# Expert phase of a fused attention and mixture-of-experts kernel: transposes four pairs ahead, sixteen row buffers

**Profile.** One profiled execution on the slowest core, in us unless ns is written; L12 is line 12 of the kernel. 1 busy time (PEld: TensorE's weight loads), 2 busy tenths in 40 slices (PEclk: granted clock), 3 DMA queues, 4 the chain that ended last, 5 costly groups with the idle time before them and its releaser, 6 DMA issues.

```text
span 1502.5 us, 44246 instructions
## 1 busy us (share of the span) xinstructions
PE 1464.5 (97%) x14149; PEld 1272.6 (85%) x14150; DVE 1229.8 (82%) x5089; ACT 1013.7 (67%) x3145; POOL 360.0 (24%) x507
## 2 busy tenths in 40 slices
PE   8999999999999999999999999999999999977997
PEld 7888888888888888888888888888888888855775
DVE  5888888888888888888988888888889888865664
ACT  5767667667677676676676676776766766733664
POOL 3112212221121122222211211222222111113777
PEclk9999999999999999999999999999999999998999
DMA  8653001000000000010000000000000000004662
GB/s 289 129 151 115 29 21 29 29 22 29 29 22 22 29 29 29 21 29 29 24 27 29 22 25 25 29 29 22 28 29 27 24 29 15 15 15 131 203 187 54
DMA packets 70403, 77.76 MB, mean 52 GB/s; under 512 B 11351, under 2 KB 64221, under 8 KB 70369
## 3 DMA queue, kind: packets, MB, share of 16 engines
q1 hardware_dynamic: 62546, 60.37, 14.3%
q0 software_dynamic: 7680, 16.93, 3.1%
q10 hardware_dynamic: 144, 0.03, 0.0%
HBM read 47.61 MB, written 33.88 MB: 54 GB/s over the span
## 4 chain that ended last, share of the span: by engine, by line
PE 93%; DVE 3%; ACT 1%; DMA 1%; POOL 1%; issue 1%; SPq 0%; POOLq 0%; DVEq 0%
PE psR L513 37%; PE psS L583 14%; PE psO L649 12%; PE psR L545 12%; PE psR L628 6%; PE psS L1468 3%; PE psR L504 2%; PE psR L1458 2%; PE psR L555 2%; PE psR L1455 1%; PE psR L1446 1%; PE psO L1446 1%; DMA lists<-stg,lrow 0%; DVE Sm L1101 0%; ACT Sm L788 0%
## 5 line engine op out<-in xcount | busy, mean ns | idle before, releaser
L788 ACT ACTIVATE Sm<-Sm,mneg 128x128 f32<-128x128 f32 (+1 forms) x1024 | 453.7, 457 | 153.4 <-DVE mneg L1086 153.4
L1086 DVE CUSTOM_DVE_ANT_0 Sm<-psS,MK 128x128 f32<-128x128 f32 (+1 forms) x1024 | 303.3, 352 | 4.0 <-PE psS L583 1.4
L781 ACT ACTIVATE PT<-psR 128x512 f32<-128x512 f32 x384 | 201.6, 597 | 133.9 <-PE psR L628 130.2
L583 PE MATMUL psS<-KT,QT 64*128 64x128 f32 (+1 forms) x2048 | 250.7, 355 | 5.4 <-DVE V L763 2.4
L788 ACT ACTIVATION_READ_ACCUMULATOR Sm<-Sm,mneg 128x1 f32 x1024 | 205.8, 201 | 0.0
L649 PE MATMUL psO<-PT,V 128*64 128x256 f32 (+1 forms) x2048 | 196.0, 334 | 0.6 <-DVE OT_lo L1106 0.3
L1101 DVE SCALAR_TENSOR_TENSOR Sm<-Sm,halve,rinv 128x512 f32<-128x512 f32 x256 | 191.4, 748 | 0.0
L583 PEld LDWEIGHTS psS<-KT,QT 64*128 64x128 f32 x2048 | 148.2, 187 | 30.7 <-issue 7.2
L649 PEld LDWEIGHTS psO<-PT,V 128*64 128x64 f32 x2048 | 127.5, 137 | 48.9 <-issue 0.8
L628 PEld LDWEIGHTS psR<-ident,Sm 64*128 64x128 f32 x3072 | 143.9, 139 | 21.0 <-DVE Sm L1101 2.5
L1092 DVE RECIPROCAL rinv<-rsum 128x4 f32<-128x4 f32 x256 | 44.0, 172 | 133.6 <-ACT Sm L788 130.3
(11 more groups left out here) (156 smaller groups left out, 3131.9 us busy)
## 6 DMA issues: line engine op xcount, KB each, us to landing
lists<-pad SPq DMA_DIRECT2D x8, 1560.0 KB, 10.3
XS<-lists SPq DMA_DIRECT2D x48, 260.0 KB, 2.9
x_in<-in_x SPq DMA_DIRECT2D x32, 256.0 KB, 3.1
ctx_in<-in_ctx SPq DMA_DIRECT2D x32, 256.0 KB, 2.7
xr<-in_x SPq DMA_DIRECT2D x32, 256.0 KB, 2.6
W2R<-in_L_ffn_weights SPq DMA_DIRECT2D x1, 2048.0 KB
out<-Y,tok POOLq DMA_INDIRECT x96
W2R<-in_L_xattn_Wv SPq DMA_DIRECT2D x2, 512.0 KB, 9.2
```

The source lines that it names most:

```text
L583: last = nc.tensor.matmul(psS[:, 2 * i + side, o:o + (it + 1) * P], QT[rows, p, it * P:(it + 1) * P], KT[rows, p, 0:(it + 1) * P], start=T ...
L781: nc.scalar.activation(PT[:, s % 2, 512 * k:512 * k + 512], psR[:, k, :], ACT.Copy).then_inc(s_pt, 1)
L788: nc.scalar.activation(v, v, ACT.Exp, bias=mneg[:, s % 2, k:k + 1], scale=-1.0, accum_out=rsum[:, s % 2, k:k + 1]).then_inc(s_exp, 1)
L1086: nc.vector.tensor_tensor_reduce(out=Sm[:, 2 * (s % 2) + i, side, cols], in0=psS[:, 2 * i + side, cols], in1=MK[:, cols], scale=-SCALE, sc ...
```

**Timings so far.**

| what | value |
|---|---|
| median of 3 runs | 1506.31 us (1503.67 to 1506.47) |
| the profiled execution's own time | 1504.26 us |
| span of the profile | 1502.5 us |
| TensorE matmul busy in the span | 1464.5 us (97%) |
| VectorE / ScalarE / GpSimd busy in the span | 82% / 67% / 24% |
| 1420 to 1445 us (expert phase): TensorE / VectorE / ScalarE / GpSimd busy | 25.00 / 16.17 / 16.20 / 18.61 us |
| mean granted TensorE clock | 0.991 |

**Computes.**

```python
x = x + attention(layernorm(x), ctx, ctx, Wq, Wk, Wv, Wo, bo, mask)      # 16 heads of 64, causal

def ffn(x):                                    # x: 8192 tokens x 256, after a layernorm
    routed_idx = argmax(x @ router_w.T + router_b, axis=-1)
    def expert_mlp(w1, b1, w2, b2):            # w1 256 x 64, w2 64 x 256, for each of 32 experts
        return relu(relu(x @ w1 + b1) @ w2 + b2)
    y_all = vmap(expert_mlp)(weights1, bias1, weights2, bias2)
    return y_all[routed_idx, arange(8192)]

x = x + ffn(layernorm(x))
```

**Patch.** The expert phase's schedule is made deeper. TensorE does `turn` four pairs and `hid` two pairs ahead of `y_of` (two and one before), and its prologue has four `turn` and two `hid` ahead of the loop. The second layer's results of a pair now fill one bank of PSUM instead of two halves of two banks, so that four pairs have a bank, and `hid` alternates between two halves of each of its two banks. ScalarE's order follows: in a turn it does `xht(u+4)`, `hidden(u+2)`, `w1_copy(u+4)`. VectorE normalises six pairs ahead of its add (three before). The loop bodies hold 16 pairs instead of 8, so there are 3 instead of 6 rounds, with 16 buffers each of XS, Y and tok; the other buffers stay at 8 (`W`).

```diff
-    U = 8
+    U = 16
+    W = 8
...
-        psY = [psS[:, 0:2, :], psS[:, 2:4, :]]
+        psY = [psS[:, n, :] for n in range(4)]
...
+        def slot(u):
+            return slice(P * (u // 2 % 2), P * (u // 2 % 2) + P)
...
-                AHEAD = 3
-                for u in range(U):
-                    last = nc.vector.memset(HT[u][HID:HID + 1, :, :], 1.0)
+                AHEAD = 6
+                for u in range(W):
+                    last = nc.vector.memset(HT[u % W][HID:HID + 1, :, :], 1.0)
...
-                for u in range(2):
+                for u in range(4):
                     w1_copy(0, u)
                     xht(0, u)
+                    if u > 0 and u < 3:
+                        hidden(0, u - 1)
 
                 def pairs_of(i, more):
                     for u in range(U):
-                        hidden(i, u)
-                        for f in (w1_copy, xht):
-                            if u + 2 < U:
-                                f(i, u + 2)
+                        for f, ahead in ((xht, 4), (hidden, 2), (w1_copy, 4)):
+                            if u + ahead < U:
+                                f(i, u + ahead)
                             elif more:
-                                f(i + 1, u + 2 - U)
+                                f(i + 1, u + ahead - U)
...
                     if free:
-                        pe.wait_ge(s_h, U * i + u - 1)
-                    nc.tensor.matmul(psH[u % 2][:, P:3 * P], ident[:], W1R[:, 0:2, 0:P], start=True, stop=True)
+                        pe.wait_ge(s_h, U * i + u - 3)
+                    nc.tensor.matmul(psH[u % 2][:, 2 * P:4 * P], ident[:], W1R[:, 0:2, 0:P], start=True, stop=True)
...
                     if free:
-                        pe.wait_ge(s_y, U * i + u - 1)
+                        pe.wait_ge(s_y, U * i + u - 3)
...
-                turn(0, 0, False)
-                turn(0, 1, False)
-                hid(0, 0, False)
+                for u in range(4):
+                    turn(0, u, u >= 2)
+                    if u > 0 and u < 3:
+                        hid(0, u - 1, False)
 
                 def pairs_of(i, first, more):
                     for u in range(U):
-                        if u + 2 < U:
-                            turn(i, u + 2)
-                        elif more:
-                            turn(i + 1, u + 2 - U)
-                        if u + 1 < U:
-                            hid(i, u + 1, not first or u + 1 >= 2)
-                        elif more:
-                            hid(i + 1, u + 1 - U)
-                        y_of(i, u, not first or u >= 2)
+                        for f, ahead, depth in ((turn, 4, 2), (hid, 2, 4), (y_of, 0, 4)):
+                            if u + ahead < U:
+                                f(i, u + ahead, not first or u + ahead >= depth)
+                            elif more:
+                                f(i + 1, u + ahead - U)
```

More of the change, by code:

```diff
@@ L1266, in attention_moe @@
         XS = [kept(f"XS{u}", [P, 2, ROW]) for u in range(U)]
[L1267 to L1270, removed]
+        XH = [kept(f"XH{u}", [P, 2, D]) for u in range(W)]
+        W1 = [kept(f"W1_{u}", [P, 2, KD * HID]) for u in range(W)]
+        XHT = [kept(f"XHT{u}", [P, 2, KD, P]) for u in range(W)]
+        HT = [kept(f"HT{u}", [HID + 1, 2, P]) for u in range(W)]
         Y = [kept(f"Y{u}", [P, 2, D]) for u in range(U)]
@@ L1346, in norm_pair @@
                     for t in range(2):
-                        last = nc.vector.tensor_scalar(XH[u][:, t, :], XS[u][:, t, 0:D], XS[u][:, t, D:D + 1],
+                        last = nc.vector.tensor_scalar(XH[u % W][:, t, :], XS[u][:, t, 0:D], XS[u][:, t, D:D + 1],
                                                        XS[u][:, t, D + 1:D + 2], ALU.subtract, ALU.mult)
@@ L1356, in add_pair @@
                     dve.wait_ge(s_y_pe, U * i + u + 1)
-                    nc.vector.scalar_tensor_tensor(out=Y[u][:], in0=psY[u % 2][:, :, 0:D], scalar=0.0,
+                    nc.vector.scalar_tensor_tensor(out=Y[u][:], in0=psY[u % 4].rearrange("p (t d) -> p t d", t=2), scalar=0.0,
                                                    in1=XS[u][:, :, 0:D], op0=ALU.max, op1=ALU.add).then_inc(s_y, 1)
@@ L1361, in w1_copy @@
                     e, = experts(dve, U * i + u, 1, 1)
-                    nc.vector.tensor_copy(W1[u][:, 1, :], W1R[:, bass.ds(e, 1), :].rearrange("p a c -> p (a c)")
+                    nc.vector.tensor_copy(W1[u % W][:, 1, :], W1R[:, bass.ds(e, 1), :].rearrange("p a c -> p (a c)")
                                           ).then_inc(s_w1[1], 1)
-                AHEAD = 3
-                for u in range(U):
-                    last = nc.vector.memset(HT[u][HID:HID + 1, :, :], 1.0)
+                AHEAD = 6
+                for u in range(W):
+                    last = nc.vector.memset(HT[u % W][HID:HID + 1, :, :], 1.0)
                 last.then_inc(s_ht1, 1)
@@ L1398, in w1_copy @@
                     e, = experts(act, U * i + u, 0, 1)
-                    nc.scalar.activation(W1[u][:, 0, :], W1R[:, bass.ds(e, 1), :].rearrange("p a c -> p (a c)"), ACT.Copy
+                    nc.scalar.activation(W1[u % W][:, 0, :], W1R[:, bass.ds(e, 1), :].rearrange("p a c -> p (a c)"), ACT.Copy
                                          ).then_inc(s_w1[0], 1)
@@ L1403, in xht @@
                     act.wait_ge(s_xh_pe, U * i + u + 1)
-                    nc.scalar.activation(XHT[u][:].rearrange("p t c q -> p (t c q)"), psXT[u % 2][:, 0:2 * KD * P], ACT.Copy
+                    nc.scalar.activation(XHT[u % W][:].rearrange("p t c q -> p (t c q)"), psXT[u % 2][:, 0:2 * KD * P], ACT.Copy
                                          ).then_inc(s_xht, 1)
@@ L1410, in hidden @@
                     for t in range(2):
-                        last = nc.scalar.activation(HT[u][0:HID, t, :], psH[u % 2][half(t), 0:P], ACT.Relu,
+                        last = nc.scalar.activation(HT[u % W][0:HID, t, :], psH[u % 2][half(t), slot(u)], ACT.Relu,
                                                     bias=B1T[half(t), bass.ds(e[t], 1)])
                     last.then_inc(s_h, 1)
-                for u in range(2):
+                for u in range(4):
                     w1_copy(0, u)
                     xht(0, u)
+                    if u > 0 and u < 3:
+                        hidden(0, u - 1)
                 def pairs_of(i, more):
                     for u in range(U):
-                        hidden(i, u)
-                        for f in (w1_copy, xht):
-                            if u + 2 < U:
-                                f(i, u + 2)
+                        for f, ahead in ((xht, 4), (hidden, 2), (w1_copy, 4)):
+                            if u + ahead < U:
+                                f(i, u + ahead)
                             elif more:
-                                f(i + 1, u + 2 - U)
+                                f(i + 1, u + ahead - U)
                 with act.Fori(0, NP // U - 1) as i:
@@ L1442, in turn @@
                     for t in range(2):
-                        xh = XH[u][:, t, :].rearrange("p (d c) -> p c d", c=KD)
+                        xh = XH[u % W][:, t, :].rearrange("p (d c) -> p c d", c=KD)
                         for c in range(KD):
@@ L1453, in hid @@
                     if free:
-                        pe.wait_ge(s_h, U * i + u - 1)
-                    nc.tensor.matmul(psH[u % 2][:, P:3 * P], ident[:], W1R[:, 0:2, 0:P], start=True, stop=True)
+                        pe.wait_ge(s_h, U * i + u - 3)
+                    nc.tensor.matmul(psH[u % 2][:, 2 * P:4 * P], ident[:], W1R[:, 0:2, 0:P], start=True, stop=True)
                     for c in range(KD):
                         for t in range(2):
-                            last = nc.tensor.matmul(psH[u % 2][half(t), 0:P], W1[u][:, t, c * HID:(c + 1) * HID], XHT[u][:, t, c, :],
+                            last = nc.tensor.matmul(psH[u % 2][half(t), slot(u)], W1[u % W][:, t, c * HID:(c + 1) * HID], XHT[u % W][:, t, c, :],
                                                     start=(c == 0), stop=(c == KD - 1))
@@ L1464, in y_of @@
                     if free:
-                        pe.wait_ge(s_y, U * i + u - 1)
+                        pe.wait_ge(s_y, U * i + u - 3)
                     pe.wait_ge(s_h, U * i + u + 1)
                     for t in range(2):
-                        last = nc.tensor.matmul(psY[u % 2][:, t, 0:D], HT[u][:, t, :],
+                        last = nc.tensor.matmul(psY[u % 4][:, t * D:t * D + D], HT[u % W][:, t, :],
                                                 W2R[0:HID + 1, bass.ds(e[t], 1), :].rearrange("p a d -> p (a d)"),
```

**Outcome.** The edit hardly moved the run time (+0.2%).

The kernel became slower by 0.2%: 1508.91 us against 1504.86 us (medians of 28 runs each), ratio 1.002 with a 95% interval of 1.0014 to 1.0026, that is 2.1 to 3.9 us. The ratio is nearer to that of the means, which lie 3.07 us apart; the medians lie 4.05 us apart. The forecast was 1508.0 us, that is 1506.3 us (the median of three runs) and a sum of +1.6 us.

The account below looks back on a forecast made before the run. The prediction took GpSimd's chain of 96 scatters to set the end, with TensorE's pair as long at 2.55 us. A 2.1 us later start less 0.5 us saved gave +1.6 us: 1508.0 us expected, range 1504.5 to 1511.0 us.

Parts of the forecast that it names:

- a sum of +1.6 us: Expert phase: a start 2.1 us later, less 0.5 us saved in the loop, gives +1.6 us for the kernel.
- a larger loss: Whole kernel: slower by over 0.2%, chance 0.15; sixteen loads and longer code could add another 3 us, giving 1511 us.
- No gain in the steady state: Expert phase's pairs: TensorE has no data wait worth naming in its 2.55 us pair, so the steady state gains nothing.
- GpSimd sets the end: Expert phase's end: GpSimd's chain of 96 scatters, 974 ns each, would set it even if TensorE had waits to remove.
- The later start: Ahead of the first second layer: two more transposes, about 0.47 us each, and a 1.11 us first layer delay scatters 2.1 us.
- TensorE's delay: Phase start: TensorE's 2.1 us outweighs VectorE's three more pairs, about 1 us each, against its 2.36 us idle.
- The half microsecond to be saved in the loop: GpSimd's scatter chain: three loop rounds instead of six may save 0.5 us of its 1.8 us of small waits.

**Why the forecast held, and which of its terms did not.**

**The main cause.** The kernel got slower because its output scatters start later, and nothing else on the end's path changed. GpSimd's chain of 96 indirect DMAs, 974 ns each and 0.30 us between them (once 0.9 us), runs without a wait from the first result to the end. From VectorE's first result of the phase, the first Y, to the end of the span it is 126.4 us before and after. TensorE now does two more pairs' transposes and one more pair's first layer before the first second layer: 6.41 us from the first transposes to it, against 4.93 us in the profile before and 4.23 to 4.45 us in two other kernels with the old order, where the second pair had less to wait for. With the old order put back and all the rest of the change kept, the kernel took 0.9994 (0.9985 to 1.0003) of before; with the new order and the row buffers and loop bodies of before 1.0011 (1.0002 to 1.0020); with the old order and 2.1 us of useless matmuls ahead of its first second layer 1.0014 (1.0005 to 1.0024). The change as made took 1.0020 (1.0014 to 1.0026) in the first comparison, 28 runs of each, and 1.0011 (1.0002 to 1.0020) in a second one on the same chip as the kernel with the useless matmuls.

**The forecast's number: in its range, and near the middle by luck.** The forecast added 1.6 us to 1506.3 us, the median of three runs of the kernel before. Over 28 runs that kernel took 1504.86 us, so that the same sum from there gives 1506.5 us, 2.4 us below the 1508.91 us measured. The sum of +1.6 us lies below the interval of the first comparison (2.1 to 3.9 us) and inside that of the second (0.3 to 3.0 us). The forecast gave 0.80 to a change within 0.2% and 0.15 to a larger loss; the measured ratio of 1.0020 stands on that line, with an interval to both sides, and the two medians are 0.27% apart.

**No gain in the steady state: right.** The forecast said that TensorE has no data wait in its pair of 2.55 us, so that a deeper order has nothing to remove. It is 2.55 to 2.56 us after, and still 2.55 us in either order when GpSimd has only half of the scatters to do. The buffers, banks and lookahead made room that nobody waited for.

**GpSimd sets the end: right, though the page hides it.** The chain that ended last put 93% of the span of before on TensorE and hardly any on GpSimd, and the changed kernel's goes, in the expert phase, over GpSimd (39%) and issue (60%). Both engines have almost the same pace there, 2.55 us a pair on TensorE and 2.56 us on GpSimd, so the chain can follow either. The flip says nothing of the time: with the old order in 16-pair loop bodies the page's chain is the changed kernel's, with the new order in 8-pair bodies it is that of before, and the times go the other way round. What tells the engines apart is a taken-away half: with 48 scatters the way from the first Y to the end fell from 126.4 to 122.3 us, in the old order. The trace of before shows it too: a pair's first scatter starts 0.82 us behind the end of its Y for the first pair, 1.01 us for the 24th, 1.97 us for the 46th and 3.80 us for the last. The Trainium skill, page "DMA: Bandwidth & Descriptors", section "Issuing engine by pattern", lists GpSimd alone for indirect transfers; nothing run here tried another engine.

**The later start: right in kind, and TensorE's work sized well.** The forecast was 2.1 us, as 0.47 us for each of two pairs' transposes and 1.11 us for the first layer. It took TensorE's delay for the larger one, against three more pairs that VectorE normalises first; that held, since VectorE still sat idle for 2.07 us ahead of its first Y (2.36 us before). From the start of the third pair's transposes to the first second layer it grew from 1.69 us (1373.21 to 1374.90) to 3.87 us (1377.09 to 1380.96), by 2.18 us. In the two profiles only 1.58 us of it arrived at the first Y. TensorE had waited 0.91 us for the normalised rows of its second pair before, and with less of that wait after, its way from the first to the third pair's transposes was 2.54 instead of 3.24 us. Where the rows are in time the full 2.18 us count: the old order with half of the scatters needed 4.23 us and the new one 6.41 us. Of 1505 us that is 0.10 to 0.145%, and the interval of the first comparison begins at 0.14%.

**The half microsecond to be saved in the loop: wrong.** The forecast took 0.5 us off because GpSimd's 1.8 us of small waits for Y looked like something that three rounds instead of six might save. Three of the four are the ordinary 0.30 us gaps under another name, and the fourth, 0.90 us, stands ahead of the 50th scatter in every profile with 96 scatters (0.87 to 0.95 us), with three rounds as with six. All gaps together make 29.5 us in both kernels, and the chain's length is 122.3 us in both, so the term measured 0. Without it the sum is +2.1 us, nearer to what was measured.

**What the profiles alone would have said: too much.** The two profiled spans differ by 6.0 us, and 4.5 us of it lie ahead of the expert phase. There the granted clock was 0.62 and 0.50 in the stretches from 25 to 35 us, and 1.00 in the other execution, although TensorE had been busy for 3.87 and 3.83 of the 5 us ahead. The kernel with the old order put back showed 0.66 over 25 to 40 us, as the changed one did, and came to the expert phase only 0.5 us earlier; two kernels whose code up to there is that of the kernel before showed 0.77. So the dip is not particular to the change. The Trainium skill, page "TensorE: Matmul & The Clock Gate", section "What's actually happening", says that the throttled clock is the default and activity releases it, and that the same kernel can differ from run to run in what it runs at the lower clock. The traces agree with both: in the profile before the clock is 0.50 from 1355 to 1366 us, with TensorE busy for 0.94 of the first 5 us, and rises to 1.00 during the six matmuls put there as a warm-up, which took 6.94 to 8.49 us in the eight profiles.

**What stays open.** The first comparison's middle is 3.0 us, the second's 1.7 us, and the mechanism explains 1.6 to 2.2 us. The intervals overlap at these values. In the first comparison the lowest of 28 runs lie 2.0 us apart (1503.22 and 1505.21 us); the rest of the distance between the medians comes from more runs of the changed kernel at the upper end. Whether it meets the clock dip of the attention phase more often than the old one is not settled: in the second comparison the mean clock was 0.9877 against 0.9885, of which the longer tail behind TensorE's last matmul explains a part.

**What to carry to other kernels.**

A deeper software pipeline moves work ahead of the first result. Where a second engine runs a fixed chain from that first result to the end, as here, extra fill is paid (2.1 us of idle matmuls ahead of the first result made the kernel 1.0014 times as long) and what is won at the drain is not seen. Before deepening, look for a wait that it would remove, and lay the period of each engine side by side: with GpSimd at 2.56 us a pair beside TensorE's 2.55 us, no reordering of TensorE could help. The levers here would be an earlier first Y, and fewer or shorter scatters up to the point where TensorE takes over: leaving half of them out gave 4.1 us of span behind the first Y. And a comparison of two traces has to start from a common point in the phase, not from the span.

**What the runs showed of the hardware that I had not expected.**

The warm-up itself varies. The same six 128x512 matmuls, ahead of the expert phase, took 6.94 to 8.49 us in the eight profiles, as the granted clock rose from 0.50 to 1.00 early or late in them, and the first transposes came 7.35 to 8.91 us after the owners were read. The dip near 30 us weighs more: with a granted clock of 1.00, 0.89, 0.77 and 0.66 over 25 to 40 us the expert phase was reached at 1362.5, about 1364, about 1365.7 and about 1366.8 us. Executions of one kernel differ by 5.6 us (1503.2 to 1508.8 us for the kernel before), more than the change is worth, and these two are the differences that the profiles show. The gap of 0.87 to 0.95 us ahead of the 50th indirect DMA, where the others are 0.30 us, was not expected either, and has no explanation here.
